# Local probes of the first attention in 64-query halves, and weights of the second attention transposed by 64-row tiles

### Which function is being tuned?

```python
# layer 0: 8 batches, S=512, 8 KV heads x 4 query heads, head size 8, windows of WIN=64
kcat = concat([previous window of k, own window of k])          # 128 keys for each 64 queries
ssim = einsum('bhgwid,bhwjd->bhgwij', qw, kcat) * SCALE
delta = i_[:, None] - (j_[None, :] - WIN)
smask = (0 <= delta <= WIN) and (not the first window, or j_ >= WIN)
s_out = einsum('bhgwij,bhwjd->bhgwid', softmax(where(smask, ssim, NEG)), vcat)
# layer 1: 8 batches, S=512, 32 query heads over 8 KV heads, head size 64, causal
scores = where(causal, einsum('bqhd,bkhd->bhqk', q, k) / sqrt(64), -1e30)
o = einsum('bhqk,bkhd->bqhd', softmax(scores), v) @ wo
```

### What does the change do?

A local probe now covers all four query heads of a KV head in one bank of 128x512. Each half of 64 queries meets only its own 128 keys, in a product with 64 output partitions; the mask is added in two halves. One maximum over 4x128 columns replaces two over 2x192.

In the layer-1 attention each 128x128 transpose becomes two transposes of 64 query rows each, into two different banks. Two key blocks (`pair`) share such a pair of banks. ScalarE copies the bank of the lower query rows, VectorE that of the upper ones, each for both blocks, to the same places of `tf` as before.

```diff
@@ -423,7 +423,7 @@
 
                 wide = (4, 2, 1, 1)[i]
                 return ([(0, range(g, g + wide)) for g in range(0, 4, wide)]
-                        + [(1, range(g, g + (2 if i else 4))) for g in range(0, 4, 2 if i else 4)])
+                        + [(1, range(4))])
 
             class Side:
 
@@ -768,7 +768,20 @@
                         e.wait_ge(c_sel[i % 2].sem, c_sel[i % 2].at(("sel", 4 * b + i)))
                     p, old = RP.take(dve, ("top", b, u, kind, gs[0]))
                     vacate(e, old)
-                    rows, n = (96, 192 if i else 128) if kind else (80, 128 * i + 128)
+                    if kind and i:
+                        for g in gs:
+                            for x in range(2):
+                                k0 = 128 * i - 64 + 64 * x
+                                e.matmul(p[64 * x:64 * x + 64, 128 * g:128 * g + 128],
+                                         Q6[0:96, 4 * hh + g, k0 + 64:k0 + 128],
+                                         K6[0:96, y, kind, hh, k0:k0 + 128], start=(g == 0), stop=False)
+                        for x in range(2):
+                            e.matmul(p[64 * x:64 * x + 64, :].rearrange("p (g k) -> p g k", g=4),
+                                     identb[:, 64 * x:64 * x + 64],
+                                     smask[:, 64 * x:64 * x + 128].unsqueeze(1).to_broadcast([128, 4, 128]),
+                                     start=False, stop=True).then_inc(pe.sem, pe.mark(("top", b, u, kind, gs[0])))
+                        return
+                    rows, n = (96, 128) if kind else (80, 128 * i + 128)
                     for k, g in enumerate(gs):
                         e.matmul(p[:, n * k:n * k + n], Q6[0:rows, 4 * hh + g, qc],
                                  K6[0:rows, y, kind, hh, 128 * i + 128 - n:128 * i + 128], start=(k == 0), stop=False)
@@ -1233,7 +1246,7 @@
 
                 def probe(b, u, kind, gs):
                     i, hh = u // 8, u % 8
-                    n = (192 if i else 128) if kind else 128 * i + 128
+                    n = 128 if kind else 128 * i + 128
                     c = 4 * hh + gs[0]
                     e.wait_ge(pe.sem, pe.at(("top", b, u, kind, gs[0])))
                     e.tensor_reduce(mm[:, i % 2, kind, c:c + len(gs)],
@@ -2076,12 +2089,16 @@
                 b, m = n // N, n % N
                 return b, m // 16, m // 4 % 4, m // 2 % 2, m % 2
 
-            def parts(g, part):
+            def pair(g, part):
                 nb = g // 2 % 4 + 1
-                return range(0, (nb + 1) // 2) if part == 0 else range((nb + 1) // 2, nb)
-
-            def taker(g, j):
-                return (act, dve)[place[g, j] % 2]
+                return tuple(range(2 * part, min(2 * part + 2, nb)))
+
+            def halves(p, js):
+                return p[:, 0:256 * len(js)].rearrange("p (k x q) -> p k x q", x=4, q=64)
+
+            def spots(g, js, u):
+                c = place[g, js[0]] % 12
+                return tf[:, c:c + len(js), :].rearrange("p k (x q) -> p k x q", x=4)[:, :, :, 64 * u:64 * u + 64]
 
             projects = []
             for b in range(-1, 8):
@@ -2273,17 +2290,24 @@
                                  ).then_inc(pe.sem, pe.mark(("qk", n)))
 
                 def turn(g, part):
-                    for j in parts(g, part):
-                        who = taker(g, j)
-                        p, old = TX.take(who, ("tf", g, j))
-                        vacate(e, old)
-                        if j == 0:
+                    js = pair(g, part)
+                    if js:
+                        banks = []
+                        for u, who in enumerate((act, dve)):
+                            p, old = TX.take(who, ("tf", g, part, u))
+                            vacate(e, old)
+                            banks.append(p)
+                        if part == 0:
                             e.wait_ge(pool_.sem, pool_.at(("p", 2 * g + 1)))
-                        for f in range(2):
-                            for r in range(2):
-                                e.transpose(p[:, 256 * f + 128 * r:256 * f + 128 * r + 128],
-                                            ef[:, (2 * g + f) % 7, r, 128 * j:128 * j + 128], ident[:]
-                                            ).then_inc(pe.sem, pe.mark(("tf", g, j)))
+                        for k, j in enumerate(js):
+                            for f in range(2):
+                                for r in range(2):
+                                    at = 256 * k + 128 * f + 64 * r
+                                    for u in range(2):
+                                        q_ = slice(64 * u, 64 * u + 64)
+                                        e.transpose(banks[u][:, at:at + 64],
+                                                    ef[q_, (2 * g + f) % 7, r, 128 * j:128 * j + 128], ident[q_, q_]
+                                                    ).then_inc(pe.sem, pe.mark(("tf", g, part, u)))
                     pe.mark(("tr", g), 0)
 
                 def times(J):
@@ -2292,9 +2316,8 @@
                     vacate(e, old)
                     if J % 16 == 0:
                         e.wait_ge(act.sem, act.at(("v", b, 1)))
-                    for g, j in ((2 * J + 1, i), (2 * J + 1, i - 1) if i else (2 * J, 0)):
-                        who = taker(g, j)
-                        e.wait_ge(who.sem, who.at(("tf", g, j)))
+                    for u, who in enumerate((act, dve)):
+                        e.wait_ge(who.sem, who.at(("tf", 2 * J + 1, i // 2, u)))
                     for j in range(i + 1):
                         for hh in range(2):
                             kv = 2 * hp + hh
@@ -2364,14 +2387,14 @@
                                      ).then_inc(act.sem, act.mark(("exp", n)))
 
                 def turn(g, part):
-                    for j in parts(g, part):
-                        c = place[g, j]
-                        if taker(g, j) is act:
-                            if c >= 12:
-                                e.wait_ge(pe.sem, pe.at(("pv", tiles[c - 12][0] // 2)))
-                            e.wait_ge(pe.sem, pe.at(("tf", g, j)))
-                            e.activation(tf[:, c % 12, :], TX.of(("tf", g, j)), ACT.Copy
-                                         ).then_inc(act.sem, act.mark(("tf", g, j)))
+                    js = pair(g, part)
+                    if js:
+                        c = place[g, js[-1]]
+                        if c >= 12:
+                            e.wait_ge(pe.sem, pe.at(("pv", tiles[c - 12][0] // 2)))
+                        e.wait_ge(pe.sem, pe.at(("tf", g, part, 0)))
+                        e.activation(spots(g, js, 0), halves(TX.of(("tf", g, part, 0)), js), ACT.Copy
+                                     ).then_inc(act.sem, act.mark(("tf", g, part, 0)))
 
                 def times(J):
                     if J >= 2:
@@ -2590,13 +2613,14 @@
                     e.reciprocal(zr[:, n % 7, :], zz[:, n % 7, :]).then_inc(dve.sem, dve.mark(("inv", n)))
 
                 def turn(g, part):
-                    for j in parts(g, part):
-                        c = place[g, j]
-                        if taker(g, j) is dve:
-                            if c >= 12:
-                                e.wait_ge(pe.sem, pe.at(("pv", tiles[c - 12][0] // 2)))
-                            e.wait_ge(pe.sem, pe.at(("tf", g, j)))
-                            e.tensor_copy(tf[:, c % 12, :], TX.of(("tf", g, j))).then_inc(dve.sem, dve.mark(("tf", g, j)))
+                    js = pair(g, part)
+                    if js:
+                        c = place[g, js[-1]]
+                        if c >= 12:
+                            e.wait_ge(pe.sem, pe.at(("pv", tiles[c - 12][0] // 2)))
+                        e.wait_ge(pe.sem, pe.at(("tf", g, part, 1)))
+                        e.tensor_copy(spots(g, js, 1), halves(TX.of(("tf", g, part, 1)), js)
+                                      ).then_inc(dve.sem, dve.mark(("tf", g, part, 1)))
 
                 def collect(J):
                     b, _, i, _, _ = unit(4 * J)
```

### Where does the old version spend its time?

How to read it: one execution, slowest core, us unless ns; L and a number is a source line. 1 busy time by engine, 2 the same in 40 slices (tenths; PEclk the granted TensorE clock), 3 DMA queues, 4 the chain that set the end, 5 groups by cost and what they waited for, 6 DMA issues and landing times.

```text
span 4767.9 us, 72906 instructions
## 1 busy us (share of the span) xinstructions
PE 4140.7 (87%) x23550; PEld 2508.8 (53%) x23551; DVE 3325.1 (70%) x9356; ACT 2001.1 (42%) x4593; POOL 1443.2 (30%) x1227
## 2 busy tenths in 40 slices
PE   6788888888888897898878899899999999978996
PEld 3444444444444453785544455454545445548995
DVE  7877877878787884457746576867676776764555
ACT  1243434343434344222224455555554555443442
POOL 0000000000000001324005455656454655544553
PEclk7899998999999998999989999999999999989998
DMA  4121121212221113872126611112111211135666
GB/s 117 19 33 40 26 43 24 41 27 38 34 39 23 32 19 102 267 237 79 35 82 104 74 55 43 54 45 62 32 58 37 59 46 46 50 139 104 111 106 163
DMA packets 320320, 327.12 MB, mean 69 GB/s; under 512 B 160934, under 2 KB 253630, under 8 KB 318814
## 3 DMA queue, kind: packets, MB, share of 16 engines
q1 hardware_dynamic: 275898, 250.27, 20.7%
q0 software_dynamic: 39936, 70.87, 8.8%
q10 hardware_dynamic: 4112, 1.32, 0.2%
HBM read 182.60 MB, written 92.94 MB: 58 GB/s over the span
## 4 chain that ended last, share of the span: by engine, by line
PE 63%; DVE 25%; ACT 3%; issue 3%; DMA 3%; SPq 2%; POOL 2%; DVEq 0%; ACTq 0%; POOLq 0%
DVE a_mm L1239 7%; PE PS L2256 6%; PE PS L2271 6%; PE PS L2284 6%; PE PS L2769 5%; PE PS L2301 5%; PE PS L2314 4%; PE PS L833 3%; PE PS L2780 3%; PE PS L773 2%; PE PS L1724 2%; PE PS L800 2%; PE PS L636 2%; DVE PS L2581 1%; PE PS L811 1%
## 5 line engine op out<-in xcount | busy, mean ns | idle before, releaser
L1239 DVE TENSOR_REDUCE a_mm<-PS 128x2 f32<-128x384 f32 (+4 forms) x1152 | 673.7, 610 | 234.3 <-PE PS L777 232.8
L970 ACT ACTIVATE a_PT<-PS 128x512 f32<-128x512 f32 x896 | 514.2, 602 | 631.5 <-PE PS L811 412.8
L2654 POOL TENSOR_TENSOR d_ef<-d_ef,d_soft 128x768 f32<-128x768 f32 (+3 forms) x512 | 641.1, 1261 | 399.4 <-DVE d_soft L2590 397.2
L2362 ACT ACTIVATE d_ef<-PS,d_soft 128x128 f32<-128x128 f32 (+3 forms) x1024 | 530.5, 525 | 405.5 <-DVE d_soft L2590 347.2
L2581 DVE CUSTOM_DVE_ANT_0 PS<-PS,d_cmask 128x128 f32<-128x128 f32 (+3 forms) x1024 | 482.2, 512 | 277.9 <-PE PS L2271 276.1
L1425 POOL DMA_INDIRECT list<-a_tok,slots x64 | 62.8, 981 | 1621.5 <-ACT a_PT L970 1382.8
L2271 PE MATMUL PS<-W 64*128 64x128 f32 (+3 forms) x2048 | 421.5, 489 | 81.1 <-ACT d_ef L2362 63.9
L773 PE MATMUL PS<-a_K,a_Q 96*128 96x192 bf16 (+4 forms) x2048 | 424.7, 286 | 66.7 <-DVE a_mm L1239 33.0
L2284 PE MATMUL PS<-ident,d_ef 128*128 128x128 f32 x2560 | 391.7, 290 | 32.5 <-POOL d_ef L2654 31.2
L2284 PEld LDWEIGHTS PS<-ident,d_ef 128*128 128x128 f32 x2560 | 283.5, 145 | 235.1 <-issue 100.3
L773 PEld LDWEIGHTS PS<-a_K,a_Q 80*128 80x128 bf16 (+1 forms) x2048 | 181.6, 103 | 379.3 <-DVE a_mm L1239 104.4
(11 more groups left out here) (381 smaller groups left out, 7761.1 us busy)
## 6 DMA issues: line engine op xcount, KB each, us to landing
W<-W SPq DMA_DIRECT2D x768, 64.0 KB, 2.0
W<-in_exp SPq DMA_DIRECT2D x96, 384.0 KB, 4.5
e_xg<-xrow SPq DMA_DIRECT2D x144, 132.5 KB, 2.1
a_Q<-scr SPq DMA_DIRECT2D x384, 32.0 KB
yrow<-bc_ob SPq DMA_DIRECT2D x48, 256.0 KB, 5.5
W<-in_exp SPq DMA_DIRECT2D x16, 768.0 KB, 10.1
scr<-a_qsp SPq DMA_DIRECT2D x24, 384.0 KB, 3.0
acc<-in_zero POOLq DMA_DIRECT2D x34, 256.0 KB, 12.1
```

Of the source, the lines that this page charges most:

```text
L970: e.activation(PT[:, 4 * (n % 2) + q4, :], RS.of(("exp", n, q4))[:, :], ACT.Exp, scale=S0).then_inc(act.sem, act.mark(("exp", n, q4)))
L1239: e.tensor_reduce(mm[:, i % 2, kind, c:c + len(gs)], RP.of(("top", b, u, kind, gs[0]))[:, 0:len(gs) * n].rearrange("p (g k) -> p g k", g=l ...
L2362: e.activation(ef[:, n % 7, r, 0:nk], S.of(("exp", n))[:, r, 0:nk], ACT.Exp, scale=-1.0, bias=nm[:, n % 7, r:r + 1], accum_out=zz[:, n % 7 ...
L2654: e.tensor_tensor(ef[:, n % 7, :, 0:nk], ef[:, n % 7, :, 0:nk], zr[:, n % 7, :].unsqueeze(2).to_broadcast([128, 2, nk]), ALU.mult).then_in ...
```

### How long did it take before?

| What | Value |
|---|---|
| time, median of 3 (lowest to highest) | 4815.79 us (4803.59 to 4815.94) |
| profiled execution, its span | 4769.71 us, 4767.9 us |
| TensorE busy, weight loads | 4140.7 us (87%), 2508.8 us (53%) |
| VectorE, ScalarE, GpSimd busy | 3325.1 us (70%), 2001.1 us (42%), 1443.2 us (30%) |
| chain that ended last | PE 63%, DVE 25% |
| 1190 to 1309 us (first attention) | PE 105.87, DVE 93.62, ACT 56.83 us of 119; granted clock 0.95 |
| 2975 to 3094 us (layer-1 attention) | PE 106.46, DVE 96.10, ACT 62.47, POOL 71.59 us of 119; granted clock 0.97 |

### Did it help?

Change in run time: -1.7%.

| Kernel | Median us (runs) | Ratio to before, 95% interval |
|---|---|---|
| before | 4813.74 (4803.59 to 4815.94) | 1 |
| changed | 4728.6 (4722.18 to 4737.32) | 0.9828 [0.9807, 0.985] |

The changed kernel takes 85 us less.

A forecast was written before the change was run, and what follows sets the result against it. TensorE was taken to set the pace in the layer-1 attention, VectorE and TensorE to alternate on the first attention's path. 4816 - 75 - 45 gave about 4696 us; predicted 4700 us, range 4620 to 4790.

The forecast's parts named there:

- the first term: First attention: VectorE's maxima 72 us less, TensorE's masks about 44 us less; as the engines alternate, 45 us counted.
- the layer-1 term: Layer-1 attention: of some 137 us of TensorE work saved by half transposes, 75 us counted at the end.
- TensorE's part in the first term: First attention: masks of 131.6 us shrink by a third, about 44 us, and the products before them in proportion.
- Two half transposes side by side: Layer-1 attention: overlapping halves with hidden loads cost about 0.054 us a block; 2,560 blocks save some 137 us of TensorE.
- The forecast's way to a slower kernel: Layer-1 transposes: half loads without overlap, 0.107 us each, add 274 us, ending near 5045 us; chance of slower 0.09.
- What of it reaches the end: Layer-1 attention: not all of some 137 us of saved TensorE work shortens the kernel; 75 us counted.
- three takers: Layer-1 attention: scores-to-scaling chain stays, turns need two banks of three, idle time lowers the 0.96 clock; none sized separately.

### Why the prediction held, and which term was mis-sized

The forecast was 4700 us, 116 us less than before, from 45 us in the first attention and 75 in the layer-1 attention. The measured time is 4728.6 us, 85 us less. The direction was right and the first term came out; the layer-1 term was mis-sized, and TensorE's part in the first term is not shown.

- **First attention, forecast 45 us: measured 44.** With that half of the change alone the kernel took 4766.46 us against 4810.41. The forecast gave VectorE 72 us less in the maxima, and they went from 203.6 to 131.5. It let TensorE's local products and masks shrink by a third: 266 us became 161, two fifths less. Of that, little shows in TensorE's busy time over the stretch (8 us less), as the times of its groups of instructions overlap. The time went with VectorE, 60 us less busy and 43 us less time, and TensorE's largest waits for a maximum fell from 108 to 67 us. No run separated the shorter maxima from the one bank in place of two, or from TensorE's share. The 45 us were set by judgment, below the 72, and not worked out, so that they came out to 1 us is in part luck.
- **Two half transposes side by side, forecast 137 us less of TensorE: 152 less in the transposes, 120 less in the stage.** The transposes were busy 237.2 us in place of 389.2, but TensorE's other products, which the change leaves alone, took back 32. With the banks of the change but full transposes TensorE was busy 1650.1 us in the layer-1 attention, with the row halves 1511.65: 138 less. The forecast's way to a slower kernel, weight loads of the halves that do not overlap and cost 0.107 us each, did not come: 14 loads of half transposes lie within 0.52 us, 0.037 each, and in all 5,120 of them were busy 221.4 us where 2,560 full ones had been 280.0. The Trainium skill, page TensorEngine Tiling (Array Packing), section Tiling Modes, says that different tiles can load weights and multiply in parallel, and that agrees with these rows.
- **What of it reaches the end, forecast 75 us: measured 40.** With that half alone the kernel took 4770.38 us against 4810.41. This is the step that failed. The forecast named three takers (the chain through the exponential, two banks of three at once, the clock) and set them at 62 us together, without a size for any of them; they took 97. In the traces of the changed kernel and of before, 32 of the 152 us come back as longer busy time of the other products and 84 as idle time of TensorE, and the stage is 36 us shorter.
- **The largest single taker is the ring of three banks.** The transposes of one or two key blocks now need two banks at once, so they wait until a copy of the blocks before has emptied one. TensorE waited 56.4 us for these copies ahead of its transposes, where it had waited 1.7. The pairs of banks without the row halves made the kernel 21 us slower than single banks, though of the 30 us that its stage grew 11 were idle time of TensorE and 19.5 longer busy time, whose cause stays open. A fourth bank in the ring, with the output projection collected two steps earlier, made the changed kernel 46 us faster (4682.51 us), and the kernel with full transposes only some 8 (4757.97 against 4766.46, with intervals that overlap). With four banks the layer-1 part is worth 75 us, without 38, so the ring takes some 37. That 75 is also the forecast's figure is partly luck, as the forecast counted the banks among its takers. The same page of the Trainium skill, section Restrictions and Gotchas, says that row tiling raises the pressure on PSUM, where different row tiles write to different banks. The 46 us against 8 agree with that; no run here put both halves into one bank.
- **The other takers.** With four banks 133 us less of busy TensorE (1626.59 to 1493.48) shorten the stage by 75. The rest is in part in waits for the exponential (77.7 us, against 67.0 with the old transposes and the same banks), for the scaling (44.5 against 33.6) and, in other places than before, for the copies (19). The granted clock over the stage is 0.96 instead of 0.98; its part was not measured apart. A sign of it, only argued: the 1,280 products with the values, the same in both kernels, are busy 327.7 us after the change and 310.1 before.

The main cause of the 85 us, then, is two gains that add up: 44 us from one maximum of VectorE in place of two in the first attention (203.6 us of maxima became 131.5), and 40 us from transposes in the layer-1 attention that keep TensorE busy 152 us less, where longer products and waits, above all for the second bank, kept the rest.

### What carries over to other kernels?

When a faster product needs more buffers at once, price the ring before the product: count the banks that one step takes, the banks in the ring, and the copy that frees them, and let a run with one more bank say what the ring costs. The saving of one group of instructions is not yet one of its engine: the local products and masks of the first attention were busy 105 us less, TensorE over the whole stretch 8 us less. Look at what the engine waits for as well: there its waits for VectorE's maxima fell by 41 us. Take a second trace of the kernel before when its profiled time lies outside its timed ones.

### What was not expected?

The stage between the attentions, equal in all kernels here, took 675 us in one trace of the kernel before and 725 to 729 us in seven others. Most of the difference is in a few pauses in the middle of that stage, the longest of them 20.57 us in the second trace of before and 22.64 in that of the kernel with the layer-1 part alone, whose releaser the profile gives only as another core or an unknown queue, in a program of one core. What they are was not tried and stays open.
